# Four attention runs of a graph-feature stage as one stream of 88 bodies, with second buffers and another order of products in a body

**Trace summary.** How to read it: one execution, slowest core, us unless ns; L and a number is a source line. 1 busy time by engine, 2 the same in 40 slices (tenths; PEclk the granted TensorE clock), 3 DMA queues, 4 the chain that set the end, 5 groups by cost and what they waited for, 6 DMA issues and landing times.

```text
span 1401.9 us, 53167 instructions
## 1 busy us (share of the span) xinstructions
PE 1215.1 (87%) x23633; PEld 770.5 (55%) x23633; DVE 673.8 (48%) x1707; ACT 514.3 (37%) x1110; POOL 408.3 (29%) x338
## 2 busy tenths in 40 slices
PE   3999968796689679967898697899899999899996
PEld 1444434675477457755776244345677774444543
DVE  4588863688678757754676332100444430100202
ACT  0352112454355446654665022011455550011420
POOL 0274711683378258834453000000000000000100
PEclk9999989898889899998999899999999999999997
DMA  8121211002000100050000574485000006777460
GB/s 357 37 85 36 71 46 63 14 15 66 15 13 16 61 17 12 12 135 22 2 0 2 174 260 157 179 295 216 30 1 1 1 0 242 264 294 295 182 240 15
DMA packets 22763, 138.12 MB, mean 99 GB/s; under 512 B 4784, under 2 KB 9776, under 8 KB 15488
## 3 DMA queue, kind: packets, MB, share of 16 engines
q1 hardware_dynamic: 17328, 127.60, 25.2%
q0 software_dynamic: 5328, 8.95, 1.9%
HBM read 130.74 MB, written 5.80 MB: 97 GB/s over the span
## 4 chain that ended last, share of the span: by engine, by line
PE 55%; issue 15%; POOL 14%; DVE 10%; ACT 3%; DMA 2%; POOLq 0%; DVEq 0%; SPq 0%; ACTq 0%
POOL arena L443 7%; PE ps_o L835 7%; PE ps_s L835 6%; PE ps_s L696 4%; PE ps_s L986 4%; POOL sorted_d L418 3%; PE ps_vh L899 3%; PE ps_s L899 3%; PE ps_vh L1022 3%; PE ps_o L1022 2%; PE ps_pt L1011 2%; PE ps_pt L725 2%; DVE arena L1504 2%; PE ps_vh L568 2%; PE ps_s L674 2%
## 5 line engine op out<-in xcount | busy, mean ns | idle before, releaser
L1166 ACT ACTIVATE arena<-ps_s 128x512 f32<-128x512 f32 x264 | 150.1, 597 | 174.1 <-PE ps_s L696 173.8
L696 PE MATMUL ps_s<-wph,arena 64*30 64x64 f16 (+1 forms) x11264 | 171.9, 209 | 30.9 <-issue 24.2
L443 POOL TENSOR_TENSOR arena<-arena 128x960 f16<-128x960 f32 (+1 forms) x84 | 163.5, 1946 | 74.1 <-PE ps_s L696 73.5
L696 PEld LDWEIGHTS ps_s<-wph,arena 64*30 64x30 f16 x11264 | 142.9, 95 | 63.6 <-issue 53.2
L418 POOL DMA_INDIRECT sorted_d<-arena,rowidx x128 | 125.2, 978 | 32.1 <-issue 31.7
L462 POOL TENSOR_TENSOR small<-small 128x1 f32<-128x1 f32 (+1 forms) x11 | 6.1, 557 | 434.6 <-DVE small L1392 420.6
L725 PE MATMUL ps_pt<-arena 128*30 128x64 f32 (+1 forms) x2816 | 88.6, 260 | 18.9 <-issue 16.9
L835 PE MATMUL ps_o<-ring,arena 128*128 128x512 f32 x208 | 94.6, 609 | 0.3 <-ACT arena L1228 0.3
L835 PE MATMUL ps_s<-ring,arena 128*128 128x512 f32 x208 | 92.8, 599 | 0.0
L725 PEld LDWEIGHTS ps_pt<-arena 128*30 128x30 f32 x2816 | 64.9, 114 | 30.2 <-issue 22.4
L449 POOL TENSOR_TENSOR arena<-arena,rsum 128x480 f32<-128x480 f32 x44 | 44.3, 1007 | 102.8 <-DVE rsum L1613 102.4
(11 more groups left out here) (332 smaller groups left out, 2085.8 us busy)
## 6 DMA issues: line engine op xcount, KB each, us to landing
ring<-in_wstream SPq DMA_DIRECT2D x50, 2048.0 KB, 7.9
arena<-feat_d SPq DMA_DIRECT2D x18, 256.0 KB, 10.4
ring<-in_wstream SPq DMA_DIRECT2D x4, 1024.0 KB, 7.7
arena<-keys_d POOLq DMA_DIRECT2D x2, 2048.0 KB, 9.3
vals<-in_wstream SPq DMA_DIRECT2D x1, 2048.0 KB, 19.4
arena<-in_wstream SPq DMA_DIRECT2D x1, 2048.0 KB, 25.2
sorted_d<-arena,rowidx POOLq DMA_INDIRECT x128, 2.2
arena<-in_wgate SPq DMA_DIRECT2D x1, 548.0 KB, 4.1
```

The lines of the kernel that those rows point to most:

```text
L443: nc.gpsimd.tensor_tensor(dst, win(n0, BP), centre(n0, BP), ALU.subtract).then_inc(S["xt_ready"], 1)
L696: mm = nc.tensor.matmul(bank[32 * qd:32 * qd + TROWS, jj * O:(jj + 1) * O], xt[q, par, k, TROWS * a:TROWS * (a + 1)], wph[layer][q, k, hl, :],
L1166: nc.scalar.activation(y_sb[:, par, 512 * i:512 * i + 512], y_bank[i % 2], ACT.Copy, scale=1.0 / WSCALE)\
```

**Timings so far.**

| what | us |
|---|---|
| median of three runs | 1406.01 (1403.93 to 1408.84) |
| the profiled execution's own time | 1403.74 |
| its span in the trace | 1401.9 |
| PE busy in the span | 1215.1 (87%) |
| DVE, ACT, POOL busy | 673.8, 514.3, 408.3 |
| first and last row maximum (one in each of 88 bodies) | 218.6 and 757.5 |
| granted TensorE clock, mean over the span | 0.951 |

**Reference program.**

```python
for m in range(4):                                  # four sort orders
    neigh = gather(feats, inds[m])                  # (B, N, 10, 64), window of 10 in that order
    gf = concat([broadcast(center), neigh - center])
x = stack(gf)[..., perm].reshape(B * N, 10, 512)    # N = 1024 points, 8 heads of 64
scores = einsum('bihd,bjhd->bhij', q, q) / 8        # 10 x 10 for each point and head
out = einsum('bhij,bjhd->bihd', softmax(scores), q)
h = (out @ W_lin.T + b_lin)                         # then a convolution: 64 outputs (layer 1), 128 (layer 2)
y = lrelu(instance_norm(conv(h))).max(over the 10)
```

**Modification.** The four runs become one numbering u = 0 to 87, and every engine goes through it without emptying its pipeline. Windows, centres and centre outputs get a second buffer each, partly in parts of the weight ring, so that those of the next run are filled while this run goes on. The turning of the sorted features and the centre products of the next run (`next_run`) stand in TensorE's program three bodies before the end of a run and use other PSUM banks. The differences of a body are written in two halves. In a step, TensorE first turns the rows of the body before, then the probabilities, then makes the scores (with eight narrow mask products in place of two wide ones), all banks of values, and `attend`. Scatters come three a body from the fifth body on, except in the first run. Normalisation of the probabilities moves from GpSimd to VectorE in the third run. ScalarE, VectorE and GpSimd are unrolled in full; TensorE keeps loops for most bodies. The first weight chunk for what follows is loaded only after the last differences.

```diff
+        fsw = ((arena, ARENA, fs_off), (ring, SLOTS * CHUNK, 0))
+        fcw = ((arena, ARENA, fc_off), (ring, SLOTS * CHUNK, 2 * CHUNK + 2 * N))
+        fs = (fs, ring[:, 0, 0:2 * FSW].rearrange("p (t n) -> p t n", t=2))
+        fc = (fc, ring[:, 2, 2 * N:4 * N].rearrange("p (t n) -> p t n", t=2))
...
+        wlin_n, wlin_c = wlin[:, 0], wlin[:, 1]
+        hcw = ((arena, ARENA, hc_off), (wlin, N, 0))
+        hc = (arena[:, hc_off:hc_off + N], wlin[:].rearrange("p w l n -> p (w l n)"))
...
             sp.wait_ge(S["ctx_ps"], 24)
             centres_in(0)
             sorted_in(0)
-            stream(0, 1)
-            for r in range(1, RUNS):
+            centres_in(1)
+            sorted_in(1)
+            for r in range(2, RUNS):
+                centres_in(r)
                 sorted_in(r)
...
 
+            sp.wait_ge(S["xt_ready"], 2 * ALL)
...
+        def xt_body(pool, u):
+
+            r, t = divmod(u, BODIES)
+            n0 = n0_of(t)
+            if t == 0:
+                pool.wait_ge(S["fsT_ev"], 4 * (r + 1))
+                pool.wait_ge(S["fh_ready"], r + 1)
+                pool.wait_ge(S["fc_in"], 64 * (r + 1))
+            for f in range(2):
+                if u >= 2:
+                    old = layer_of(u - 2)
+                    pool.wait_ge(S["y_done"], y_count(u - 2, old) + banks(old) // 2 * (f + 1))
+                lo = n0 + HALF * f
+                dst = xt[:, u % 2, :, KW * HALF * f:KW * HALF * (f + 1)].rearrange("p t (n k) -> p t n k", k=KW)
+                skip = 5 if t == 0 and f == 0 else 0
+                if skip:
+                    nc.gpsimd.tensor_tensor(dst[:, :, 0:skip, :], fh[:, r % 2], centre(r, 0, skip), ALU.subtract)
+                nc.gpsimd.tensor_tensor(dst[:, :, skip:HALF, :], win(r, lo + skip, HALF - skip),
+                                        centre(r, lo + skip, HALF - skip), ALU.subtract).then_inc(S["xt_ready"], 1)
+
+        def norm_on_pool(u):
+            return u // BODIES == RUNS - 1
...
-                layer, b = divmod(r, B)
-                pool.wait_ge(S["fsT_ev"], 4 * (r + 1))
-                pool.wait_ge(S["fh_ready"], r + 1)
-                pool.wait_ge(S["fc_in"], 64 * (r + 1))
-                xt_body(pool, r, 0, 0)
-                if r:
+            xt_body(pool, 0)
+            xt_body(pool, 1)
+            for v in range(ALL):
...
-                        step(t, t % 2)
+                    first, each = (0, 2) if r == 0 else (4, 3)
+                    for j in range(each * (t - first), each * (t - first + 1)):
+                        if 0 <= j < METHODS * NBLK:
+                            scatter(pool, r + 1, j)
...
+        def sorted_bank(r, q):
+            return (pt_bank, h_bank)[q % 2] if r else ps_s[:, q // 2, q % 2]
...
+            def scores(u, par, layer):
...
+                pe.wait_ge(S["wp_low"], 1)
+                pe.wait_ge(S["xt_ready"], first)
+                if not isinstance(u, int) or u:
+                    pe.wait_ge(S["sub_done"], free)
+                for j in range(4):
                     for hb in range(2):
                         q = slice(64 * hb, 64 * hb + 64)
-                        nc.tensor.matmul(ps_s[:, 0, hb, 0:256], maskl[q, :], maskr[q, :], start=True, stop=False,
-                                         skip_group_check=True)
+                        nc.tensor.matmul(ps_s[32 * j:32 * j + 32, 0, hb, 0:256], maskl[q, :], maskr[q, :], start=True,
+                                         stop=False, skip_group_check=True)
+                for half in range(2):
+                    if half:
+                        pe.wait_ge(S["wp_low"], 1)
+                        pe.wait_ge(S["xt_ready"], second)
                     for g in range(4):
                         for k in range(2):
                             for j in range(4):
+                                a = tile_at(layer, g, j)
+                                if a // 8 != half:
+                                    continue
                                 for hb in range(2):
-                                    a = tile_at(layer, g, j)
...
-                def step(t, par):
-
-                    st = isinstance(t, int)
-                    more = not st or t + 1 < BODIES
-                    if more:
-                        values(t + 1, 1 - par, 0)
-                        if nb > 2:
-                            values(t + 1, 1 - par, 1)
-                    if not st or t >= 1:
-                        turn_rows(t - 1, 1 - par)
-                    turn_probs(t, par)
-                    if not st or t + 2 < BODIES:
-                        scores(t + 2, par)
-                    if more:
-                        for i in range(nb // 2, nb):
-                            values(t + 1, 1 - par, i)
-                    if st and t == BODIES - 1 and r + 1 < RUNS:
-                        sorted_transposes(pe, r + 1, 0)
-                        sorted_transposes(pe, r + 1, 1)
-                    attend(t, par)
-
...
+            def step(u, par, layer=None, features=0):
+
+                at = (lambda v: layer_of(v)) if isinstance(u, int) else (lambda v: layer)
+                last = isinstance(u, int) and u + 1 == ALL
+                if not isinstance(u, int) or u >= 1:
+                    turn_rows(u - 1, 1 - par, at(u - 1), features)
+                if not isinstance(u, int) or u >= 0:
+                    turn_probs(u, par)
+                if not isinstance(u, int) or u + 2 < ALL:
+                    scores(u + 2, par, at(u + 2))
+                if not last:
+                    nxt = at(u + 1)
+                    values(u + 1, 1 - par, nxt, 0)
+                    values(u + 1, 1 - par, nxt, 1)
+                if not last:
+                    for i in range(2, banks(nxt)):
+                        values(u + 1, 1 - par, nxt, i)
+                if not isinstance(u, int) or u >= 0:
+                    attend(u, par, at(u))
+
+            def steps(lo, hi, features=0):
+
+                with pe.Fori(lo, hi, 2) as u:
+                    step(u, lo % 2, layer_of(lo), features)
+                    step(u + 1, 1 - lo % 2, layer_of(lo), features)
+
+            def next_run(r):
+                for q in range(4):
+                    sorted_transposes(pe, r, q)
+                centre_output(r, 0)
+                centre_output(r, 1)
+                pe.wait_ge(S["hc_ready"], 2 * r + 2)
+
+            scores(0, 0, 0)
+            centre_output(0, 0)
+            centre_output(0, 1)
+            step(-1, 1)
+            ctx_groups(pe, 31, 32)
+            pe.wait_ge(S["hc_ready"], 2)
+            for u in range(3):
+                step(u, u % 2)
+            steps(3, BODIES - 3)
+            next_run(1)
+            steps(BODIES - 3, BODIES + 3)
+            batch_features(0)
+            steps(BODIES + 3, 2 * BODIES - 3, 1)
+            next_run(2)
+            for u in range(2 * BODIES - 3, 2 * BODIES + 3):
+                step(u, u % 2)
+            batch_features(1)
+            steps(2 * BODIES + 3, 3 * BODIES - 3, 2)
+            next_run(3)
+            steps(3 * BODIES - 3, 4 * BODIES - 3)
+            for u in range(4 * BODIES - 3, ALL):
+                step(u, u % 2)
+            turn_rows(ALL - 1, 1, 1)
...
+            for u in range(-1, ALL):
+                r, t = divmod(u, BODIES)
+                if u >= 0:
+                    probs_out(u)
+                if u + 1 < ALL:
+                    nb = banks(layer_of(u + 1))
+                    exponentials(u + 1)
+                    values_out(u + 1, 0)
+                    values_out(u + 1, 1)
+                if u + 1 < ALL:
+                    for i in range(2, nb):
+                        values_out(u + 1, i)
+                if u >= 0:
+                    rows_out(u)
+                if u < 0:
                     ctx_out(31, 32)
...
+                if u + 1 < ALL:
+                    row_max(u + 1)
+                if u >= 1:
+                    post(u - 1)
+                if r >= 1 and t == 0:
+                    run_statistics(r - 1)
+                    if r <= B:
+                        raw_output(r - 1)
+                if u + 1 < ALL:
+                    sums(u + 1)
+                if 1 <= r < RUNS and t == 1:
```

More of the change, by code:

```diff
@@ L34 @@
 RUNS = 2 * B
+ALL = RUNS * BODIES
 OUTC = (64, 128)
@@ L289, in build, with layer_of, banks, y_count @@
         block = ctx.enter_context(nc.Block())
-        def banks(r):
-            return OUTC[r // B] // 32
         def tile_at(layer, g, j):
             return 4 * g + j if layer else 8 * (g % 2) + 4 * (g // 2) + j
[L298 to L303, removed]
+        def layer_of(u):
+            return u // (B * BODIES)
+        def banks(layer):
+            return OUTC[layer] // 32
+        def y_count(u, layer):
+            return banks(0) * u if not layer else banks(1) * u - (banks(1) - banks(0)) * B * BODIES
         @block.sync
@@ L445, in norm, with win, centre @@
[L445 to L449, removed]
```

(201 more changed lines are left out.)

382 lines of the change are left out of this document (80 added, 302 removed).

**Effect.** The kernel now needs 4.0% more time.

The changed kernel takes 1461.27 us (median of three runs, 1459.76 to 1463.02) against 1406.01 us. The ratio is 1.0399, with a 95% interval of 1.037 to 1.0429. It is slower by 55 us.

What follows compares the result with a forecast made beforehand. TensorE's own order was taken to bound layer-2 bodies, GpSimd close behind while it scatters. Costs of +55 to +60 us against -40 to -50 made about +12 us: 1416 us, between 1376 and 1440.

Steps and rivals of the forecast that it cites:

- The wait per body: Layer-2 attention bodies: TensorE's new waits cost 1.0 us in each of 35 to 40 bodies, +35 to +40 us.
- the uncovered copy: Behind the attention product: turning the rows waits for ScalarE's copy, about 0.8 us in layer 2, 0.6 us in layer 1.
- the wait between banks: Values on TensorE: four banks through two PSUM banks wait for ScalarE's evictions, some 0.3 us more.
- 0.3 us a body, +10 us: Layer-1 attention bodies: the new waits perhaps cost 0.3 us net each, +10 us in all.
- The other side of the forecast: TensorE's new waits fall into existing issue stops, layer-2 bodies grow 0.3 us only: about 1380 us; chance of faster 0.37.
- the credit for the stream: Attention stage: joining the runs saves time at seams and through fewer unrolled TensorE bodies, -40 to -50 us.
- three seams: Between runs: 20 us lost at each, about 8 us of TensorE work stays, some 25 to 35 us given back.
- ten fewer unrolled bodies: TensorE's program: unrolled bodies show issue stops of 2.1 us; about ten fewer give back up to 15 us.
- the 12 us forecast: GpSimd in eleven layer-1 bodies: three scatters with differences take 5.7 us where bodies took about 4.5, +12 us.
- 20 us as lost at a seam: Between two runs: slow bodies at and around the seam were estimated to lose 20 us.
- The two row maxima 10.7 us apart: Taken as standing at a seam, against 5.7 us between attention products in a looped layer-2 body.
- The term that the forecast put at nothing: VectorE's work in the attention stage: the prediction names no cost for it.

Runs made afterwards that it cites:

- run 2: Not a follow-up: the second of the kernel's own four runs of bodies, in layer 1; 129.5 us in the kernel before, 145.0 us in the changed kernel.

**Why the prediction was wrong.**

It forecast 1416 us in a range up to 1440, slower by 10 us; the kernel came out slower by 55 us. The direction and the waits of the new order were right, the sum was not.

**The main cause is the order inside a body.** In the changed kernel TensorE turns the rows right behind the attention product and makes all banks of values later. The kernel before with this order alone takes 1464.6 us against 1409.8, ratio 1.0398; the changed kernel has 1.0399. The changed kernel with half of the values put back ahead of the rows takes 1404.9 us, ratio 0.998. TensorE's waits for ScalarE's copy of the rows rose from 5.9 us to 60.4 us and those for evictions of values from 3.9 to 18.3 us.

**The wait per body was sized right in layer 2.** The prediction gave 0.8 us for the uncovered copy and 0.3 us for the wait between banks, together 35 to 40 us for layer 2. Measured: 0.85 and 0.40 us in a body, and 35.1 us in the two layer-2 runs of the old kernel with the late values alone (20.7 and 14.4).

**In layer 1 it was right for a looped body and too small for a run.** The prediction netted the cost to 0.3 us a body, +10 us, on the idea that GpSimd held those bodies anyway. In that same kernel looped bodies grew by 0.3 to 0.4 us, but the two layer-1 runs lost 17.5 us, and 3.2 us more went behind the last row maximum. So the order costs 56 us where 45 to 50 had been put down.

**Stops for issue swallowed a part of the wait only.** The other side of the forecast was that the new waits would fall into stops for issue that are there anyway. In the old kernel with the late values these stops did fall, from 47.7 to 31.6 us. But they stand in the unrolled bodies and in the first passes of loops, and the looped bodies paid the wait in full: layer-2 bodies grew by 0.9 to 1.2 us. In the changed kernel 80 of 88 bodies show the wait for the copy.

**The step that failed is the credit for the stream**, 25 to 35 us for three seams and up to 15 us for ten fewer unrolled bodies, with nothing put against it but the scatters. All of the stream without the order is worth 0.2% (0.998, interval 0.9962 to 0.9998), 3 us. Dense scatters took a part of it: with two in a body instead of three in the second and third run (26 of 32 kept there) the ratio is 0.9874, so about 15 us were lost to them. That is near the 12 us forecast, but by luck: in the profiles 4.5 us of it lie in run 2, the layer-1 run that the forecast meant, and 9.2 us in run 3, which it left out. What remains, some 18 us, is all that the stream gives, where 40 to 50 had been put down.

**Where the 18 us come from.** The starts of the row maxima show it, the kernel before against the stream with early values and two scatters:

- The three bodies on either side of each seam took 51.2, 50.8 and 57.2 us and take 46.2, 48.7 and 46.4 us: 17.9 us less, and not 25 to 35. Six looped bodies took 27 to 32 us and take 29 to 31. So the forecast was about right to take 20 us as lost at a seam (it was 21 to 25), but 16 to 19 of them are still lost. (The two row maxima 10.7 us apart that it started from are the first two of run 2; across the seam it was 16.7 us.)
- The rest of the last run became 14.0 us shorter, 10.3 us of it in its first four bodies behind those. There TensorE's program has no unrolled bodies any more, and its stops for issue in that run fell from 9.5 to 3.5 us. In all four runs together they fell from 47.7 to 43.1 us only, so fewer unrolled bodies gave less than the 15 us.
- The rest of the two layer-1 runs became 11.0 us longer. In the third run nothing changed, and what follows the last row maximum grew by 5.1 us.

Together that is 15.7 us between the two profiled executions, where the ratio gives 18.

**The term that the forecast put at nothing is VectorE.** From the kernel before to the stream with early values and two scatters TensorE's waits for VectorE rose from 10.8 to 36.7 us, while those for GpSimd fell from 28.5 to 2.9 us. The trace shows three places. In a looped layer-1 body of the kernel before, VectorE normalises the probabilities before GpSimd starts on the differences:

```profile
403.38 0.66 DVE L1617 TENSOR_TENSOR arena<-arena,rsum 128x480 f32<-128x480 f32 x1
...
404.02 1.89 POOL L443 TENSOR_TENSOR arena<-arena 128x960 f16<-128x960 f32 x1
```

In the stream with early values and two scatters GpSimd has already begun, and the normalisation takes twice as long. The row maximum, the subtraction and TensorE's next scores come later by that:

```profile
412.06 2.03 POOL L461 TENSOR_TENSOR arena<-ring 128x480 f16<-128x480 f32 x2
...
413.32 1.28 DVE L1618 TENSOR_TENSOR arena<-arena,rsum 128x480 f32<-128x480 f32 x1
...
416.15 0.30 PE L674 MATMUL ps_s<-maskr,maskl 64*32 64x256 f16 x8 [0.77 <-DVE arena L1601]
```

This wait of 0.77 us stands in 20 bodies, about 15 us. VectorE's operations of such a body add up to 4.7 us, and the body takes 4.7 us where it took 4.2 and 4.7 to 4.9 in turn. Second, VectorE converts the next run's centres (1.21 and 1.23 us) between two bodies of the run and no longer at the seam: TensorE then waits 3.2 us in runs 1 and 2 and 2.5 us in run 3, 8.9 us. Third, VectorE makes a run's statistics and copies its maxima between the second and the third row maximum of the next run; behind the first seam TensorE waits 5.7 us for the normalisation that follows them. No run took one of the three away, so what each is worth in time, and that they are all of the missing credit, is not shown.

**What to carry to other kernels.**

When TensorE is full, put a product that doesn't need the last result between a product and the operation that reads its copied output. A copy of 0.59 us with its hand-overs cost 0.85 us in each layer-2 body that left it uncovered. Before two parts of a change are judged together, run each alone: here a stream worth 0.2% by itself carried an order that cost 4%. When one engine's waits are taken away, look at what the next engine has to do in the same body: here VectorE was full in layer 1 as soon as the waits for GpSimd were gone. Side work bunched on an engine that feeds the critical one sets the pace of those bodies: three indirect DMAs with the differences made 5.9 us of GpSimd in bodies that could go at 4.7.

**What the runs showed of the hardware.**

VectorE's normalisation depends on what GpSimd does when it begins. In the stream with early values and two scatters the 42 of 66 that began while one of GpSimd's elementwise operations ran took 0.70 to 2.45 us, and the other 24 took 0.66 us each. In the kernel before three of 44 began so and took 2.09 to 2.36 us, and 41 took 0.66.

Short waits in every body did not lower TensorE's clock. The stretches table of the changed kernel for 700 to 760 us (busy time of each engine and instructions, then granted clock, DMA share and GB/s):

```profile
700.00:760.00 60.00, 46.97 (x2248) 39.56 (x2245) 36.44 (x74) 35.97 (x66) 28.05 (x29) 1.00 0.00 0
```

The clock stayed at its upper level (2.4 GHz) although TensorE was idle 13 of 60 us, nearly all of it in pieces of 0.4 and 0.85 us. The Trainium skill, "TensorE: Matmul & The Clock Gate", section "A second HAM failure mode: psum-queue depth-cycling", tells of a kernel that goes round the PSUM banks in each iteration, in which frequent short idles between groups of matmuls made the clock swing; this stretch doesn't show it. Behind the first seam the clock did fall, with stops for issue of 1.0 to 1.5 us among the matmuls:

```profile
342.00:350.00 8.00, 6.92 (x96) 3.62 (x82) 3.41 (x6) 4.99 (x9) 1.75 (x2) 1.00 0.00 0
350.00:366.00 16.00, 10.72 (x482) 8.79 (x482) 9.17 (x30) 5.32 (x10) 4.16 (x5) 0.69 0.01 4
```

The 0.69 is a mean over a stretch with both levels (1.2 and 2.4 GHz). The kernel with the early values shows 0.69 too, from 360 to 376 us, and the kernel before 0.79 there and 0.71 from 376 to 392 us, so this is not the cause of the 55 us. Over the whole span the mean is 0.951 before and 0.939 in the changed kernel, but the old kernel with the late values lost as much at 0.946.

TensorE's stops for issue are long. In the changed kernel the last one lay in the first unrolled body behind a loop:

```profile
809.98 1.17 PE L709 MATMUL ps_s<-wph,arena 64*30 64x128 f16 x35 [3.83 <-issue]
```

What follows the last row maximum grew from 644.4 to 652.2 us, and this stop fills half of that. Such stops stand in unrolled code and in the first passes of loops. The few that the traces show in later passes (1.08 us at 454.53 in the changed kernel) end 0.1 to 0.2 us after GpSimd's first half of the differences and are taken here as waits for it. The Trainium skill, "Runtime: NRT & Kernel Launch", section "Instruction fetch mechanics", says that instructions are fetched in blocks of 16 KiB and that crossing a block is mostly hidden. The page of the profile agrees on the blocks (84 packets and 1.38 MB in the larger of the two instruction queues before, 16.4 KB each; 67 and 1.10 MB in the changed kernel). If the stops are fetches, they were not hidden here; no run tested that.
